# The fine bank takes the f32 coupling times the summed tanh, and the small matrices move from GpSimd to VectorE and ScalarE

**Profiler page.** The page is one execution under the profiler, slowest core; times in us unless marked ns, Lnnn a source line. Parts: engine busy times, 40 slices in busy tenths (PEclk is TensorE's granted clock), DMA queues, the critical chain, the costliest instruction groups (busy, mean ns, idle before and its releaser), DMA issues.

```text
span 51.7 us, 908 instructions; the slowest of 8 cores (49.7 to 51.7 us)
## 1 busy us (share of the span) xinstructions
PE 41.0 (79%) x300; PEld 28.7 (56%) x300; DVE 31.0 (60%) x95; ACT 23.7 (46%) x69; POOL 17.4 (34%) x43
## 2 busy tenths in 40 slices
PE   0049766499999999997999588985996989979920
PEld 0023233357799998945884275651852845768700
DVE  3999989987995999996805760425244110490060
ACT  4769240580473574949004812540409862597000
POOL 4899888989890555500050230000000000000000
PEclk9999999655557999999999999999999999999999
DMA  0388999999898988500000000000000000000002
GB/s 0 33 180 120 241 336 297 177 146 247 228 393 285 298 279 336 203 38 0 0 0 0 0 6 0 0 0 0 0 0 0 0 0 13 0 0 0 0 0 102
DMA packets 1908, 5.11 MB, mean 99 GB/s; under 512 B 352, under 2 KB 1008, under 8 KB 1648
## 3 DMA queue, kind: packets, MB, share of 16 engines
q1 hardware_dynamic: 1904, 5.06, 36.8%
HBM read 4.93 MB, written 0.13 MB: 98 GB/s over the span
## 4 chain that ended last, share of the span: by engine, by line
PE 49%; DVE 22%; DMA 10%; ACT 7%; issue 6%; SPq 2%; DVEq 0%
DMA xf<-in_x_feat 10%; PE psum L369 7%; PE psum L787 5%; PE psum L775 4%; PE psum L338 4%; PE psum L258 3%; DVE qc L718 3%; PE psum L771 2%; PE psum L274 2%; PE psum L818 2%; DVE comb L738 2%; PE psum L322 2%; PE psum L284 2%; DVE cadd L713 2%; PE psum L819 2%
## 5 line engine op out<-in xcount | busy, mean ns | idle before, releaser
L258 PE MATMUL psum<-diag 128*128 128x512 f16 x26 | 9.3, 426 | 3.3 <-POOL diag L517 3.3
L258 PEld LDWEIGHTS psum<-diag 128*128 128x128 f16 x26 | 2.8, 111 | 4.6 <-POOL diag L517 3.3
L593 ACT ACTIVATE csq<-qc 128x129 f32<-128x129 f16 (+1 forms) x6 | 1.9, 310 | 5.1 <-DVE qc L718 4.7
L718 DVE TENSOR_TENSOR_SCAN qc<-cgrow,cond_u,cadd 128x128 f32<-128x128 f32 (+1 forms) x6 | 4.1, 727 | 0.1
L369 PE MATMUL psum<-w_dn,hid 128*128 128x256 f32 x16 | 3.7, 384 | 0.4 <-DVE hid L475 0.4
L775 PE MATMUL psum<-cth,c 128*128 128x128 f16 x28 | 3.4, 261 | 0.6 <-DVE c L690 0.4
L369 PEld LDWEIGHTS psum<-w_dn,hid 128*128 128x128 f32 x16 | 3.0, 190 | 1.0 <-issue 0.6
L775 PEld LDWEIGHTS psum<-cth,c 128*128 128x128 f16 x28 | 2.4, 119 | 1.5 <-ACT cth L595 0.7
L787 PE MATMUL psum<-wkt,wqt 128*128 128x256 f32 x8 | 2.9, 507 | 0.0
L478 DVE TENSOR_TENSOR y<-psum,x 128x256 f32<-128x256 f32 x1 | 0.4, 425 | 2.9 <-PE psum L369 2.9
L517 POOL TENSOR_SCALAR diag<-ident 128x128 f16<-128x128 f32 x6 | 2.0, 353 | 0.2
(11 more groups left out here) (232 smaller groups left out, 110.6 us busy)
## 6 DMA issues: line engine op xcount, KB each, us to landing
w_gu<-in_w_gate_up_t SPq DMA_DIRECT2D x1, 2048.0 KB, 14.5
w_dn<-in_w_down_t SPq DMA_DIRECT2D x1, 1024.0 KB, 16.5
ct<-in_coupling_t SPq DMA_DIRECT2D x1, 256.0 KB, 3.5
wqt<-in_wq_t SPq DMA_DIRECT2D x1, 256.0 KB, 4.7
wkt<-in_wk_t SPq DMA_DIRECT2D x1, 256.0 KB, 5.3
wvt<-in_wv_t SPq DMA_DIRECT2D x1, 256.0 KB, 5.6
wo_sb<-in_wo SPq DMA_DIRECT2D x1, 256.0 KB, 6.1
xf<-in_x_feat SPq DMA_DIRECT2D x1, 128.0 KB, 5.0
```

The source lines that it names most:

```text
L258: mm(psum[:, to, :], diag[:, PLUS, :], diag[:, 0:BANK // P, :], start=True, stop=True)
L593: nc.scalar.activation(csq[:, r % 2, c, :], qc[r][:, c, 0:T + 1], ACT.Square, scale=(DT / 6.0) ** 0.5 / UNIT).then_inc(s["csq_done"], 1)
L718: scan(qc[r + 1][:, c, 1:T + 1], cgrow[:, r % 2, c, :], cadd[:, r % 2, c, :], cond_u[:, c:c + 1], ALU.mult, ALU.add).then_inc(s["cq_done"], 1)
```

**Old kernel.**

| what | value |
|---|---|
| time, median of 3 runs | 53.43 us (53.42 to 53.52) |
| the profiled execution's own time | 53.49 us |
| its span on the slowest core (core 5) | 51.7 us |
| spans of the eight cores | 49.7 to 51.7 us |
| mean granted TensorE clock, core 5 / the others | 0.934 / 1.000 |
| busy, TensorE / VectorE / ScalarE / GpSimd | 41.0 / 31.0 / 23.7 / 17.4 us |

**Computes.**

```python
def _derivative(q, p, drive, coupling, bias):
    i_couple = jnp.tanh(q) @ coupling.T
    dq = q - q ** 3 / 3.0 - p + drive + i_couple + bias
    dp = EPSILON * (q + ALPHA - BETA * p)
    return (dq, dp)
...
# 128 RK4 steps of this in a scan, T=128, N=256
x = x + attn(cond(cond_2048, cond_2048, x, coupling, bias), ...)
x = x + ffn(cond2(x, cond_2048, ...), ...)
```

**Modification.** The f16 halves of the coupling (`c_hi`, `c_lo`), the low halves of the drive and of the tanh, and their products go. The fine bank takes one f32 product for the drive and four f32 products of the coupling with `th_sum`, the sum of neighbouring tanh values, which VectorE makes. `m3` and the basis of `mc` are made on VectorE, `still`, `alpha`, `mc` and `c_third` on ScalarE; the sum of neighbouring states (`q_sum`) moves from TensorE to VectorE. In the first sweep VectorE takes the cube earlier, the selector `sel` moves to the second sweep, and `bias_d` and `p_start`, which only the fallback reads, move behind the tail.

```diff
@@ GpSimd
-            pool.wait_ge(s["at_n_done"], 1)
-            nc.gpsimd.tensor_scalar(m3_g ...); (mc_id ...); tensor_tensor(m3 ...); (mc_mid ...); (mc_g ...); (mc_id ...); (mc_sum ...)
-            nc.gpsimd.tensor_scalar(c_u[:, :, :], ct ...); (c_hi ...); (alpha ...); (mc_g ...); (mc_sum ...); (mc ...)
-            nc.gpsimd.tensor_tensor(c_lo[:, :, :], c_u[:, :, :], c_hi[:, :, :], ALU.subtract)
-            nc.gpsimd.tensor_scalar(drive_x ...); tensor_tensor(drive_u ...); tensor_tensor(d_lo ...)
@@ ScalarE
+            def weighed_rows():
+                for c in range(NC):
+                    nc.scalar.activation(still[:, c, :], np_row[:, 0:T], ACT.Identity, bias=bias_e[:, c:c + 1], scale=v_rate[:, c:c + 1])
...
                 if r == 0:
+                    weighed_rows()
                     nc.scalar.activation(c_neg ...)
+                    for c in range(NC):
+                        nc.scalar.activation(alpha[:, c, :], np_row[:, 0:T], ACT.Copy, scale=a_rate[:, c:c + 1])
+                if r == 1:
+                    nc.scalar.activation(c_third ...)
+                    nc.scalar.activation(mc[:, :], at_mid[:, :], ACT.Copy, scale=-W_RATE * BETA)
@@ VectorE, sweeps
             squared(0)
+            v_rate, bias_e, a_rate
             at_both, m1
-            bias_d, bias_e, v_rate, p_start, still (x2)
+            cubed(0)
             c_16
             d_hi
             for r in range(SWEEPS):
                 if r:
                     squared(r)
-                cubed for every r
-                if r == 0:
+                    cubed(r)
+                if r == 1:
                     sel8, sel
-                if r == 1:
-                    c_third
+                if r == 0:
+                    m3, at_one, at_mid
                 if r == SWEEPS - 1:
+                    stt(out=drive_u[:, :, :], in0=xf[:, :, :], scalar=DRIVE, in1=still[:, :, :], ...)
                     swing
@@ VectorE, fine stage
             wh
-            th_lo, both_sq
+            summed(0)
+            summed(1)
+            q_sum
             open_w
+            both_sq
-            curb from both_sq and bank(1)
+            curb from both_sq and q_sum
             comb, resid_16
...
             tail_dve(dve, tail)
+            bias_d, p_start
             ok_of ...
@@ TensorE, fine bank
-            add(4, FINE_DRIVE, d_hi[:, :, :], start=True)
-            add(4, FINE_DRIVE, d_lo[:, :, :])
-            for k in range(NC):
-                for at in range(2):
-                    products(4, c_hi, k, th2[:, k, at:T + at])
-                    products(4, c_lo, k, th2[:, k, at:T + at])
+            mm(psum[:, 4, 0:N], id_fine[:, :], drive_u[:, :, :], start=True, stop=False)
             for c in range(NC):
-                for at in range(2):
-                    last = mm(psum[:, 1, c * P:(c + 1) * P], ident[:, 0:P], q_end[:, c, at:T + at], ...)
                 mm(psum[:, 3, c * P:(c + 1) * P], q_end[:, c, 0:T], ident[:, 0:P], start=(c == 0), stop=False)
+            products(4, ct, 0, th_sum[:, 0, :])
             wh turned into bank 3
-            for k in range(NC):
-                for at in range(2):
-                    products(4, c_hi, k, th_lo[:, k, at:T + at])
+            products(4, ct, 1, th_sum[:, 1, :])
             pushed(4, m3, q_tok)
```

More of the change, by code:

```diff
@@ L58 @@
 COUPLE = UNIT * DT / 4.0
-FINE = 2.0 * UNIT / DRIVE
+FINE = 2.0 / DRIVE
 W_UNIT = 128.0
@@ L74 @@
 CHECKS = 4
-DIAGS = [1.0, FINE, 2.0 / 3.0, 1.0 / 3.0, -0.5, 2.0 ** -10]
-PLUS, FINE_DRIVE, TWO_THIRDS, THIRD, MINUS_HALF, BENT = range(len(DIAGS))
+DIAGS = [1.0, 2.0 / 3.0 / UNIT, 1.0 / 3.0, -0.5, 2.0 ** -10]
+PLUS, TWO_THIRDS, THIRD, MINUS_HALF, BENT = range(len(DIAGS))
 ALU = mybir.AluOpType
@@ L115, in fhn_attention_ffn @@
         ident = sb("ident", [P, T + 1])
-        id_neg, id_over, id_under = [sb(n, [P, P]) for n in ("id_neg", "id_over", "id_under")]
+        id_neg, id_over, id_under, id_fine = [sb(n, [P, P]) for n in ("id_neg", "id_over", "id_under", "id_fine")]
         causal = sb("causal", [P, T])
@@ L131, in fhn_attention_ffn @@
         m1 = sb("m1", [P, T], F16)
-        mc_id, mc_mid, mc_g, mc_sum, m3_g = [sb(n, [P, T]) for n in ("mc_id", "mc_mid", "mc_g", "mc_sum", "m3_g")]
+        at_one, at_mid = sb("at_one", [P, T]), sb("at_mid", [P, T])
         mc = sb("mc", [P, T], F16)
         m3 = sb("m3", [P, T])
-        alpha = sb("alpha", [P, T], F16)
-        bias_d, bias_e, v_rate = [sb(n, [P, NC]) for n in ("bias_d", "bias_e", "v_rate")]
+        alpha = sb("alpha", [P, NC, T], F16)
+        bias_d, bias_e, v_rate, a_rate = [sb(n, [P, NC]) for n in ("bias_d", "bias_e", "v_rate", "a_rate")]
         still = sb("still", [P, NC, T])
[L140 to L143, removed]
+        drive_u = sb("drive_u", [P, NC, T])
+        d_hi = sb("d_hi", [P, NC, T], F16)
+        c_16, c_neg, c_third = [sb(n, [P, NC, N], F16) for n in ("c_16", "c_neg", "c_third")]
         cond_u = sb("cond_u", [P, NC])
@@ L168, in fhn_attention_ffn @@
         th = sb("th", [P, NC, T + 1])
-        th_lo = sb("th_lo", [P, NC, T + 1], F16)
+        th_sum = sb("th_sum", [P, NC, T])
         sq = sb("sq", [P, NC, T + 1])
         q_tok = sb("q_tok", [P, N])
-        both_sq, curb, less, comb = [sb(n, [P, NC, T]) for n in ("both_sq", "curb", "less", "comb")]
+        both_sq, q_sum, curb, less, comb = [sb(n, [P, NC, T]) for n in ("both_sq", "q_sum", "curb", "less", "comb")]
         grow = sb("grow", [P, NC, T])
@@ L224, in fhn_attention_ffn @@
                  "zeroed consts diags id_done rows_done t_done sel_done bias_done still_done cond_done decay_done guess_done starts_done "
-                 "kept_done np_done at_n_done m1_done mc_done m3_done alpha_done drive_x_done drive_u_done d_hi_done d_lo_done "
-                 "c_16_done c_neg_done c_third_done c_u_done c_hi_done c_lo_done "
+                 "kept_done np_done at_n_done m1_done at_mid_done mc_done m3_done rate_done alpha_done drive_u_done d_hi_done "
+                 "c_16_done c_neg_done c_third_done "
                  "csq_done cth_done cprod_done cgrow_done ccub_done cps_done cadd_done cq_done qt_psum qt_done "
                  "gap_psum swing_done open_at_done turned_psum wh_done open_w_done bent_done th_sq_done edge_done bent_w_done "
-                 "th_done sq_done th_lo_done both_sq_done sum_psum q_tok_psum q_tok_done curb_done less_done comb_done grow_done "
+                 "th_done sq_done th_sum_done both_sq_done q_sum_done q_tok_psum q_tok_done curb_done less_done comb_done grow_done "
                  "fine_psum resid_done dq0_done dq_sq_done d_th_done d_bent_done dqt_psum dqt_done turn_psum add1_done dq1_done "
@@ L521, in _ @@
                 nc.gpsimd.tensor_copy(qc[r][:, :, 0], cond_u[:, :]).then_inc(s["starts_done"], 1)
-            for to, times in ((id_neg, -1.0), (id_over, 1.0 / UNIT), (id_under, -1.0 / UNIT)):
+            for to, times in ((id_neg, -1.0), (id_over, 1.0 / UNIT), (id_under, -1.0 / UNIT), (id_fine, FINE)):
                 nc.gpsimd.tensor_scalar(to[:, :], ident[:, 0:P], times, 0.0, ALU.mult, ALU.add).then_inc(s["id_done"], 1)
@@ L560, in _ @@
-            pool.wait_ge(s["drive_u_done"], 1)
-            pool.wait_ge(s["d_hi_done"], 1)
-            nc.gpsimd.tensor_tensor(d_lo[:, :, :], drive_u[:, :, :], d_hi[:, :, :], ALU.subtract).then_inc(s["d_lo_done"], 1)
             pool.wait_ge(s["bent_done"], 1)
@@ L588, in _ @@
                 nc.scalar.activation(guess[:, c, :], minus_t[:, :], ACT.Exp, scale=decay[:, c:c + 1]).then_inc(s["guess_done"], 1)
+            def weighed_rows():
+                act.wait_ge(s["np_done"], 1)
+                act.wait_ge(s["rate_done"], 3)
+                for c in range(NC):
+                    nc.scalar.activation(still[:, c, :], np_row[:, 0:T], ACT.Identity, bias=bias_e[:, c:c + 1],
+                                         scale=v_rate[:, c:c + 1]).then_inc(s["still_done"], 1)
             for r in range(SWEEPS):
@@ L602, in _ @@
                 if r == 0:
+                    weighed_rows()
                     act.wait_ge(s["c_16_done"], 1)
                     nc.scalar.activation(c_neg[:, :, :], c_16[:, :, :], ACT.Copy, scale=-1.0).then_inc(s["c_neg_done"], 1)
+                    for c in range(NC):
+                        nc.scalar.activation(alpha[:, c, :], np_row[:, 0:T], ACT.Copy, scale=a_rate[:, c:c + 1]).then_inc(s["alpha_done"], 1)
+                if r == 1:
+                    nc.scalar.activation(c_third[:, :, :], c_16[:, :, :], ACT.Copy, scale=1.0 / 3.0).then_inc(s["c_third_done"], 1)
+                    act.wait_ge(s["at_mid_done"], 2)
+                    nc.scalar.activation(mc[:, :], at_mid[:, :], ACT.Copy, scale=-W_RATE * BETA).then_inc(s["mc_done"], 1)
             nc.scalar.activation(open_at[:, :, :], cprod[:, (SWEEPS - 1) % 2, :, :], ACT.Identity, bias=ones[:, 0:1],
@@ L616, in _ @@
             act.wait_ge(s["q_tok_psum"], 1)
```

(83 more changed lines are left out.)

**Outcome.** Faster: a run takes 3.5% less time than it did.

| | before | after |
|---|---|---|
| time, median (lowest to highest) | 53.48 us (53.42 to 53.68, 4 runs) | 52.29 us (51.26 to 53.09, 4 runs) |
| span of the slowest core, profiled execution | 51.7 us | 49.4 us |
| spans of the eight cores, same execution | 49.7 to 51.7 us | 48.5 to 49.4 us |
| busy, TensorE / VectorE / ScalarE / GpSimd | 41.0 / 31.0 / 23.7 / 17.4 us | 38.8 / 29.2 / 25.3 / 8.5 us |

The ratio of after to before is 0.9653, 95% interval 0.9584 to 0.9722. It leaves out the two of the four executions of after in which one core ended 1.4 and 2.1 us behind the others; by the medians of all four the gain is 1.2 us.

A forecast was written before the change was run, and what follows sets the result against it. Up to about 17 us VectorE's scans and products, and between them TensorE's fold, were taken as the bound. Sweeps minus 1.0 us, fine stage zero, end plus 0.2 us: minus 0.8 us, 52.6 us, range 51.4 to 53.3 us.

The forecast's parts named there:

- faster scans of the second sweep gain little: Second sweep, behind the first two sums: TensorE's fold of 1.71 us sets the pace, so shorter VectorE scans gain little.
- VectorE's savings between the first and the second sum: First sweep's scans give back about 0.4 us and the instructions between them 0.3 us, with GpSimd's work gone.
- The size of the scans: First sweep: a pair of scans takes 1.17 us, against 0.74 us for a later pair with GpSimd idle; about 0.4 us gained.
- The 0.54 us of the first cube: VectorE's cube in the first sweep, 0.54 us against 0.89 us in the third; moving it ahead of the features frees 0.54 us.
- the fine stage at zero: Fine stage: VectorE sets the end and gains an estimated 0.5 us of work, the comb may shrink as much; counted zero.
- The comb: Fine stage: an instruction of 0.99 us beside GpSimd's product, which may shrink by as much as VectorE's added 0.5 us.
- the first sweep and the end: First sweep: cube and selector leave, three small matrix instructions enter, net gain 0.3 us; behind the output, plus 0.2 us.
- The two small instructions behind the output: End of the kernel: two instructions of two columns move ahead of the check of 0.09 us, costing 0.2 us.
- The way to slower: Before the fine bank: TensorE idles, its clock falls, folds take 1.71 us, ending near 54.3 us; chance of slower 0.11.

**Why the prediction was right or wrong.**

**The main cause.** The kernel became faster because GpSimd no longer works beside VectorE during the sweeps. With seventeen of its old instructions put back, and nothing else changed, the new kernel took 53.77 us instead of 52.29 us, more than the 53.36 us of the old one. VectorE's instructions get shorter: the pairs of scans between the first sweeps take 0.86 us on every core, where they took up to 1.93 us, and a product of neighbouring states takes 0.42 us instead of up to 1.20 us. TensorE's clock does not explain the gain of the medians. A few more filler matmuls (they only keep TensorE at work) held the clock through the fold of the attention weights, which runs behind the second sweep's sum; with them in both kernels the change is worth 1.4 us (52.48 to 51.05 us). They are worth 0.9 us in the old kernel and 1.2 us in the new one, where one late core of eight is enough to set the time. In single executions the clock does add to the gain: in the profile of the new kernel the fold is short on all eight cores, in that of the old one on three, and these two lie 2.2 us apart (53.49 and 51.26 us).

**Wrong: "Behind this TensorE sets the pace with the fold, so faster scans of the second sweep gain little."** This step put the stretch from the second to the third `cadd` (VectorE's instruction that takes a sweep's sum over from TensorE) at zero. It gave 1.92 us on the slowest core, the largest term of all. The step took the 1.71 us of the fold as fixed and as the only limit, and neither holds. The fold's length was the price of a clock that had fallen (granted clock 0.56 from 9 to 12 us), and it was 0.86 us in the profile after. And behind a short fold the long scans set the pace: in the old kernel with more fillers the fold took 1.03 us, TensorE waited 0.98 us for the scans, and the stretch still took 4.58 us on the slowest core; in the new kernel with the same fillers it took 3.00 us. How the 1.92 us divide between fold and scans stays open, as both changed at once on that core. The argument does hold where the clock is low on all cores: with the fillers of the first sweep taken out of the new kernel VectorE was as fast as with them, the fold was slow on all eight cores, and the time was 53.44 us.

**Right on one core, by luck on the slowest: VectorE's savings between the first and the second sum.** The forecast was 0.7 us, for shorter scans and products. On a core whose fold was short in both kernels, and where TensorE waited for VectorE's cube, it was 0.76 us. On the slowest core it was 0.81 us, but by another way: TensorE's sums ahead of the fold took 1.05 us instead of 1.86 us, as the clock was up. The size of the scans was also off, since the 0.74 us taken as their length without GpSimd belong to another pair: they went from 1.17 to 0.86 us and gave 0.31 us, not 0.4 us. The 0.54 us of the first cube, which the prediction set beside 0.89 us for the third, are only the piece in the chain; the whole instruction took 0.62 us, and GpSimd worked beside it too.

**Wrong: the fine stage at zero.** It became longer by 0.39 to 0.95 us over the eight cores, and the fine bank alone, put into the old kernel, cost 0.5 us (53.86 us against 53.36 us). TensorE's sixteen products were not what this stage waited for on the slowest core. VectorE got more instructions, and three GpSimd instructions that stay run beside them: the two sums of the tanh took 1.28 us. The comb, an instruction that was hoped to shrink by about 0.5 us, went from 0.99 to 0.84 us on the slowest core, and on the five cores where it had taken 0.42 to 0.43 us it now takes 0.83 us.

**Mis-sized: the first sweep and the end.** The first sweep was to give 0.3 us and gave 0.08 us, since with the cube out of the way `cadd` waits for TensorE's products. On six of eight cores these ran at the lower clock (1.02 to 1.04 us for eight), and `cadd` began at 7.75 to 8.35 us; on the other two (0.63 and 0.76 us) it began at 7.5 us. The two small instructions behind the output were put at 0.2 us; the last part of the kernel became longer by 0.12 to 0.17 us.

**The way to slower did not come.** TensorE did not lose its clock ahead of the fine bank: the fold there took 1.03 us on every core of both profiles. The danger was real in another place, the first two sweeps, where it decides single executions: 51.26 us with no late core, 53.1 us with one core 2 us behind.

On the sum: 0.8 us was forecast, 1.2 us came by the medians, and 1.9 us by the ratio of 0.9653, more than twice the forecast. That 52.29 us lies within the range of 51.4 to 53.3 us is in part luck: the largest gain was left out, and the price of the fine stage and the late cores, also left out, took much of it back.

The Trainium skill, TensorE: Matmul & The Clock Gate, "HAM oscillation — how this bites in real kernels", describes a loop in a kernel that waits for DMAs: the waits between groups of matmuls lower TensorE's clock, and the matmuls behind them start slow. The runs with more and with fewer fillers agree, at 51.05 and 53.44 us.

**What to carry to other kernels.**

When one engine's matmul takes twice as long in one place as in another, do not sum with the long value alone: ask whether its clock was low there, and which engine sets the pace once the matmul is short. Work that is "off the path" on GpSimd can be on the path where VectorE reads two tiles from SBUF beside it, as the product of 1.20 us here; compare the same VectorE instruction in a place with GpSimd idle. And when a kernel's time is that of the slowest of eight cores, look at one instruction on all eight before calling a difference typical: in the new kernel a few filler matmuls in places where TensorE waits anyway took the spread of the times from 1.8 us to 0.2 us.

**What the runs showed of the hardware.**

The mean granted clock of a core can read 1.000 although its clock was low. In one execution of the new kernel (53.11 us) core 6 shows 1.000, and its fold took 1.92 us against 1.03 us on core 0; on core 5 of the old kernel, whose granted clock reads 0.56 from 9 to 12 us, the same fold took 1.91 us. The duration of one matmul, compared over cores, is the surer sign. The Trainium skill, TensorE: Matmul & The Clock Gate, "Seeing it yourself", warns that the clock's trace events have been seen to be unreliable; this row agrees.

The same order of instructions can meet GpSimd in different phases: with the fold short on all cores, the old kernel with more fillers still had second pairs of scans of 0.86 us on four cores and of 1.26 to 1.93 us on the four others, so cores ended at 49.7 or at about 50.5 us.
